# Splitting the 53-row stores of a deformable-sampling stage into 48 and 5 rows

### What does this kernel compute?

```python
xp = x @ w_in + b_in
x1 = gelu(ln(depthwise_conv(x)))
offset = x1 @ w_off + b_off
mask = softmax((x1 @ w_mask + b_mask).reshape(B, H, W, G, K))
y = dcnv3_core(xp, offset, mask) @ w_out + b_out     # bilinear sampling of 9 taps
x = x + gamma1 * ln(y, ln1_g, ln1_b)                 # these tokens are stored
```

### Which lines change?

Each store of 53 rows of a half image is issued as two transfers, of 48 and of 5 rows; the store of the other 3 rows stays. The waits count six transfers instead of four.

```diff
 SHEETS = 2
+STORES = ((SHIFT, SHIFT + 48, 0), (SHIFT + 48, SIDE, 48), (0, SHIFT, SIDE - SHIFT))
...
                 for b in range(2):
-                    for y0, y1, r0 in ((SHIFT, SIDE, 0), (0, SHIFT, SIDE - SHIFT)):
+                    for y0, y1, r0 in STORES:
                         dst = ov[(n // CHUNKS) * 2 + b, r0:r0 + y1 - y0, bass.ds(c0, w)]
                         sp.dma_start(dst, src[b * SIDE + y0:b * SIDE + y1]).then_inc(stored[a], 16)
...
                     if later and j == 1:
-                        sp.wait_ge(stored[0], n * 64)
+                        sp.wait_ge(stored[0], n * len(STORES) * 32)
                         load_x(n, 0)
...
                     if later and j == 6:
-                        sp.wait_ge(stored[1], n * 64)
+                        sp.wait_ge(stored[1], n * len(STORES) * 32)
                         load_x(n, 1)
...
             for a in range(2):
                 store(NCH - 1, a)
-                sp.wait_ge(stored[a], NCH * 64)
+                sp.wait_ge(stored[a], NCH * len(STORES) * 32)
```

### What does the profiler show before the change?

One profiled execution on the slowest core, in us unless ns is written; L12 is line 12 of the kernel. 1 busy time (PEld: TensorE's weight loads), 2 busy tenths in 40 slices (PEclk: granted clock), 3 DMA queues, 4 the chain that ended last, 5 costly groups with the idle time before them and its releaser, 6 DMA issues. The chain is left out here.

```text
span 7441.0 us, 179712 instructions
## 1 busy us (share of the span) xinstructions
PE 5384.7 (72%) x66770; PEld 4298.9 (58%) x66770; DVE 4685.3 (63%) x9867; ACT 3111.1 (42%) x6093; POOL 2067.7 (28%) x1846
## 2 busy tenths in 40 slices
PE   5773454454555757777779978466888888887999
PEld 3442343343443434444469976345777777776999
DVE  4776877777774755555556653135666666765666
ACT  2333444343441235555522222015666666663222
POOL 2545766666662311010111110001111111111111
PEclk7886777777777989999989998688999999998999
DMA  4223444444442210000011112641000000001111
GB/s 99 78 86 99 137 140 139 141 141 136 140 141 82 92 36 26 22 26 22 22 42 42 44 41 43 122 86 43 15 15 16 15 15 16 16 15 35 41 43 37
DMA packets 415951, 473.29 MB, mean 64 GB/s; under 512 B 233236, under 2 KB 370617, under 8 KB 405067
## 3 DMA queue, kind: packets, MB, share of 16 engines
q1 hardware_dynamic: 381835, 429.08, 21.5%
q10 hardware_dynamic: 33536, 36.98, 1.7%
HBM read 297.07 MB, written 181.69 MB: 64 GB/s over the span
## 5 line engine op out<-in xcount | busy, mean ns | idle before, releaser
L1189 PE MATMUL sa_y_ps<-sa_band,sa_v 64*32 64x112 f32 x25088 | 669.8, 370 | 835.4 <-DMA sa_band<-sheets 730.3
L810 POOL TENSOR_TENSOR sa_part<-sa_hat,sa_hatm 112x400 f32<-112x400 f32 x1008 | 1055.4, 1084 | 492.5 <-DVE sa_hatm L972 492.5
L1189 PEld LDWEIGHTS sa_y_ps<-sa_band,sa_v 64*32 64x32 f32 x25088 | 560.1, 126 | 939.7 <-issue 924.9
L1578 ACT ACTIVATE m_hT<-m_hp,m_b 128x448 f32<-128x448 f32 x504 | 320.4, 636 | 752.0 <-PE m_hp L102 539.6
L983 DVE TENSOR_TENSOR sa_wt_ps<-sa_wt_ps,sa_part 112x400 f32<-112x400 f32 x1008 | 581.2, 577 | 74.8 <-ACT sa_wt_ps L1114 49.0
L100 PE MATMUL m_yp<-m_w_high,m_h_high 128*112 128x256 f32 x1792 | 506.1, 282 | 0.0
L101 PE MATMUL m_yp<-m_w_low,m_h_high 128*112 128x256 f32 x1792 | 502.0, 280 | 0.0
L102 PE MATMUL m_yp<-m_w_high,m_h_low 128*112 128x256 f32 x1792 | 501.9, 280 | 0.0
L100 PE MATMUL sp_g_ps<-sp_x_high,sp_wq_high 128*128 128x260 f32 x1176 | 403.9, 343 | 122.0 <-ACT sp_kB L2966 107.4
L2809 POOL TENSOR_TENSOR sp_rstd<-sp_mv,sp_half 128x1 f32<-128x1 f32 x98 | 54.0, 551 | 1294.5 <-DVE sp_mv L2859 1294.5
L2966 ACT ACTIVATE sp_kB<-sp_g_ps,sp_bq 32x260 f32<-32x260 f32 x784 | 366.7, 468 | 31.5 <-PE sp_g_ps L102 24.0
(11 more groups left out here) (249 smaller groups left out, 14440.2 us busy)
## 6 DMA issues: line engine op xcount, KB each, us to landing
sa_band<-sheets SPq DMA_DIRECT2D x448, 154.0 KB, 3.2
sheets<-sa_wt SPq DMA_DIRECT2D x224, 171.5 KB
sa_band<-sheets SPq DMA_DIRECT2D x224, 112.0 KB, 3.0
m_xt<-one SPq DMA_DIRECT2D x56, 448.0 KB
two<-m_yo SPq DMA_DIRECT2D x56, 448.0 KB
sa_band<-sheets SPq DMA_DIRECT2D x224, 98.0 KB, 3.1
om<-fr_oms SPq DMA_DIRECT2D x14, 1512.0 KB, 6.9
sa_om<-om ACTq DMA_DIRECT2D x107, 189.0 KB, 5.4
```

The lines of the kernel that those rows point to most:

```text
L810: pool.tensor_tensor(part[:, two, k].rearrange("p s (t g) -> p s t g", g=GROUPS), gx.to_broadcast(shape), gy.to_broadcast(shape), ALU.mult ...
L1189: ins = pe.matmul(to[:, c], v_sb[rows, (q + dx) % RING, group * GC:(group + 2) * GC], band[rows, q % 2, :, at:at + 2].rearrange("p y g -> ...
L1578: nc.scalar.activation(hT[:, c], hp[:, (k * HC + c) % 4, 0:MT], ACT.Gelu, bias=b1_sb[:, c:c + 1]).then_inc(h_ready, 1)
```

### How long did it take before?

| | |
|---|---|
| median of 3 runs | 7435.2 us (7433.31 to 7435.92) |
| profiled execution, its own time | 7442.63 us |
| span of the profile | 7441.0 us |
| busy: PE, DVE, ACT, POOL | 5384.7, 4685.3, 3111.1, 2067.7 us |
| sampling, 785 to 2350 us: PE waited for the band reads | 682.6 us, 93 times |
| the same stretch: the SP queue's load waited for the store | 168.5 us, 25 times |
| 1520 to 1533 us: DVE busy, DMA share | 12.67 of 13.00 us, 0.51 |
| 1483 to 1508 us: DVE busy, DMA share | 9.59 of 25.00 us, 0.35 |

### What was expected?

It took nearly always busy VectorE, 11.85 us a column, as the sampling stage's floor. The 2.65 us above it over 112 columns gave 297 us, less 25 us about 270 us gained: 7165 us, range 7105 to 7250.

### What happened to the run time?

Run time went down by 3.4%.

The kernel with 48 and 5 rows takes 7185.66 us (median of 4 runs, 7180.85 to 7191.05), the one before 7435.56 us beside it: a ratio of 0.9664, interval 0.9647 to 0.968, 250 us less. The forecast was 7165 us with a range of 7105 to 7250. The profiled span went from 7441.0 to 7184.6 us, 256.4 us less.

The account below looks back on a forecast made before the run.

Parts of the forecast that it names:

- the 53 rows are not spread over the engines as 112 rows are: Finished-token stores on the SP queue: 53 rows are not spread over the DMA engines; 48 rows should be.
- a reading that was partly wrong: SP queue: 424 KB stored in 28 us, until the load waiting for it starts; 15 GB/s against 93 for the load.
- The rival, slow strided rows in DRAM: Store slow by strided DRAM rows, not row count; nothing freed, 56 more issues cost 26 us, 7461 us; slower: chance 0.03.
- the delay reaches TensorE by the queue: Sampling stage: the store's long hold of an engine delays band reads, sheets and column loads, all ahead of TensorE.
- 11.85 us a column is the floor: Sampling stage, between stores: sheets of successive columns follow every 11.85 us, with VectorE nearly always busy.
- The mis-sized term: Sampling stage: 14.5 us a column less 11.85 leaves 2.65 us, over 112 columns 297 us, before 25 us is taken off.
- the extra issues and for catching up: 25 us taken off the gain, for 56 added transfers on the SP queue and catching up that VectorE already does.
- the sum: Sampling stage: 2.65 us a column over 112 columns, 297 us, less 25 us, leaves a gain of about 270 us.

### Why was the prediction right?

**The main cause, as the runs show it.** The kernel gains 250 us (7435.6 to 7185.7 us) because the rows of a store are now shared over many DMA engines, where a 53-row store lay on one. Such a store lasted 21.5 us and delayed what was issued behind it: the slowest band read took 13.5 us to land (4.5 after), the slowest load of column values 8.9 us (5.4 after), and with the load of x moved away the queue waited up to 11.3 us for the sheets. The proof is in the row counts alone; the profile shows the engines only as a mean. Fullest engine is worked out by the rule that a transfer goes over as many engines as the largest number up to 16 that divides its rows; the other columns are measured.

| rows of a half image go out as | rows on the fullest engine | wait for the store at the stage's end, us | slowest band read, us | VectorE's wait for ScalarE's copy of TensorE's result, us | time, us |
|---|---|---|---|---|---|
| 53 + 3 (before) | 54 | 13.3 | 13.5 | 251.2 | 7435.6 to 7438.5 |
| 47 + 6 + 3 | 49 | 12.7 | 12.8 | 206.2 | 7394.6 |
| 46 + 7 + 3 | 25 | 6.8 | 6.9 | 28.8 | 7215.7 |
| 27 + 26 + 3 | 6 | 1.9 | 5.7 | 16.3 | 7182.6 |
| 48 + 5 + 3 (the change) | 5 | 1.6 | 4.5 | 17.6 | 7185.7 |

The wait at the end goes with the second column, about 0.25 to 0.32 us a row, through all five kernels. The Trainium skill states the rule for the fullest engine in its page "DMA: Bandwidth & Descriptors", section "Why a DMA increments its semaphore by 16 and not by 1": the largest k up to 16 that divides the slowest dimension of both sides. These runs agree: 47 rows cost 12.7 us where 48 cost 1.6.

**That the 53 rows are not spread over the engines as 112 rows are: right, from a reading that was partly wrong.** It was inferred from 424 KB of store in 28 us, 15 GB/s, against 448 KB of load in 4.8 us, 93 GB/s. But the load that starts 28 us after that store did not wait for it. There the walk changes from one image half to the next, TensorE waited 20.8 us for new column values, and the SP queue's long wait between 1478 and 1510 us was for ScalarE, as its list of waits shows (us in total, times, longest us):

```profile
SPq L31 <- ACT sa_wt L1121: 14.4, 2, 14.2
SPq L733 <- DMA sheets<-sa_wt: 0.5, 1, 0.5
```

The next store shows what a store lasts: 21.5 us, from 1554.40 to the load that did wait for it, at 1575.86. Nearly all others before the change have 20.9 to 21.9 us, so about 20 GB/s. That is still far from 93, and so the conclusion stood.

```profile
1554.40 7.41 SPq L749 DMA_DIRECT2D one<-sa_res  x4
1561.96 5.21 SPq L733 DMA_DIRECT2D sa_band<-sheets  x8
1567.39 1.92 SPq L724 DMA_DIRECT2D sheets<-sa_wt  x2
1575.86 0.35 SPq L738 DMA_DIRECT2D sa_res<-in_x  x1
```

The rival, slow strided rows in DRAM, would have had 7461 us; the gain speaks against it, and 47 and 6 rows, which write to the same places and stay slow, rule it out.

**That the delay reaches TensorE by the queue: right, and not by the wait that stands out.** TensorE's wait for the bands fell by 244 us, 730.3 to 486.1, and behind it VectorE's wait for ScalarE's copy of TensorE's result by 234 us, 251.2 to 17.6. The SP queue's wait of 168.5 us for the store looked like the obvious loss; with the 53-row store kept and the load moved one or two columns later, that wait vanished, the wait for the sheets grew by 144.5 us, VectorE still waited 242.1 us, and the kernel took 7425.1 us. What stays open is how much of the harm is late landing and how much the longer issue (a store and the eight band reads behind it took 12.6 and 12.8 us to issue in two places before, 9.4 and 8.2 us after): both come and go together in these runs.

**That 11.85 us a column is the floor: nearly right between stores, not as the mean.** Three plain columns kept exactly that pace, with VectorE busy for 34.50 of their 35.56 us, before and after; other columns took about 12.0 us. The mean over 93 columns fell only to 12.35 us.

**The mis-sized term: all that a column takes beyond the floor was put down to the stores, less 25 us.** Over 112 columns that promised 297 us, and 250 came. The 25 us were taken off for the extra issues and for catching up, and neither is what was lacking: a column with a store of six transfers takes 11.99 us (1441.02 to 1453.01), and the mean of 14.5 us from which the sum started held the catching up already (the column from 1469.85 to 1479.49 us before took 9.6). What was lacking is time that columns lose without any 53-row store. The walk over the chunks is written as two loops of six, which turn back ten times in all, and ten times VectorE stands idle while it waits for nothing that the profile shows, before the change and after it alike (us in total, times, longest us):

```profile
DVE sa_most_g L942 <- issue: 30.0, 10, 3.6
DVE sa_most_g L943 <- issue: 29.7, 10, 3.6
```

In the trace after, such a column takes 14.3 us (1476.99 to 1491.28). It holds the store of a chunk's first half, but the store is not the reason: in the first chunk with a store, where no loop turns, the same column takes 12.1 us (786.42 to 798.53).

```profile
786.42 0.81 SPq L725 DMA_DIRECT2D sheets<-sa_wt  x2
787.51 2.70 SPq L750 DMA_DIRECT2D one<-sa_res  x6
...
798.53 0.84 SPq L725 DMA_DIRECT2D sheets<-sa_wt  x2
```

That it is the turn of the loop follows from count and place; no run took the loop away. The other is the change of image halves, where TensorE waits 17.5 us for new column values (20.8 before) and the column takes 23.1 us (1372.12 to 1395.22). Ten columns at some 2.4 us and one at 11.3 us make 35 of the 46 us by which the 93 columns (1148.3 us) lie over 93 x 11.85 = 1102 us; the rest is 0.1 us in each of the others. Outside the 93 columns two more errors nearly cancelled: the eight columns ahead of the first store gained nothing, where the sum had 21 us, and the stretch behind the last looped store gained 49.0 us, where its eleven columns had 29. That 25 us taken off for other reasons brought the sum within 21 us of the result was luck in part.

### What carries over to other kernels?

Count the rows of a transfer before its bytes: 53 or 47 rows, both primes, went out as if on one DMA engine here, and cutting them into numbers with a large divisor up to 16 mended it (27 + 26 was as good as 48 + 5, 47 + 6 was not). The sign in a profile is a rate of some 20 GB/s, where a load of the same tokens had 93, and slow landings of other transfers in the same stretch. When a wait stands out in a queue, move it before believing it: here it only changed its name. And a mean taken over a whole stage holds losses of several causes: before all of it is credited to one, look for the columns that cost more without it.

### What was not expected of the hardware?

The cost of the held engine is far from proportional to the time for which it is held. From 54 to 49 rows on it the kernel gains 44 us, 8.8 us a row; from 49 to 25 rows 179 us, 7.5 a row; from 25 to 5 rows only 30 us, 1.5 a row. The bend lies near 25 rows, where a store lasts about as long as a column (12.3 us against 12.0); only that one point was measured there. An estimate from these traces fits: if a store costs what it lasts beyond one column, the 25 stores for which the load waited before cost 25 x (21.5 - 12.0) = 238 us, with 47 and 6 rows 25 x (20.0 - 12.0) = 200 us, and with 46 and 7 rows 25 x 0.3 = 8 us. Over the time of the changed kernel they took 250, 209 and 30 us. No run tried this by itself.

VectorE's operations got slower when it and GpSimd were busier. The same scaled add of 112 x 256 elements, before and then after, from the groups of VectorE's instructions between 785 and 1930 us (count, busy us, mean ns, idle before):

```profile
L1016 DVE SCALAR_TENSOR_TENSOR sa_res<-sa_tok,sa_rstd,sa_res 112x256 f32<-112x256 f32 x79 | 74.3, 940 | 6.0 <-DVE sa_tok L1009 3.9
```

```profile
L1017 DVE SCALAR_TENSOR_TENSOR sa_res<-sa_tok,sa_rstd,sa_res 112x256 f32<-112x256 f32 x93 | 103.7, 1115 | 7.1 <-DVE sa_tok L1010 4.7
```

It went from 940 to 1115 ns, while GpSimd's busy share of the 93 columns rose from 69% (930.6 of 1351 us) to 83% (950.8 of 1149 us). The additions into PSUM kept their 576 ns. Single operations in the trace before show how it goes together: while GpSimd stood idle this add took 0.48 us (at 1469.90, 1506.82 and 1587.96 us), and while GpSimd worked, 0.96 to 1.17 us (at 1481.21, 1530.87 and 1566.75 us among others). In the 93 columns VectorE lost 243 us of idle time, and 41 us of that went back into slower operations (1032.6 us busy before, 1074.0 after). That the two engines get in each other's way was not tried by itself.
